# A deformable convolution on one core: loops written out, first phase and side work put in another order

**Trace summary.** The page is one execution under the profiler, slowest core; times in us unless marked ns, Lnnn a source line. Parts: engine busy times, 40 slices in busy tenths (PEclk is TensorE's granted clock), DMA queues, the critical chain, the costliest instruction groups (busy, mean ns, idle before and its releaser), DMA issues.

```text
span 3915.4 us, 63471 instructions
## 1 busy us (share of the span) xinstructions
PE 3551.5 (91%) x14830; PEld 2243.7 (57%) x14830; DVE 3164.4 (81%) x8651; ACT 2209.1 (56%) x4273; POOL 2812.5 (72%) x2600
## 2 busy tenths in 40 slices
PE   8999898998999889999899998998999888888888
PEld 6665565655655556565565565655655555555555
DVE  4588787877878778778788787877978888888887
ACT  4466564655556556555555565655656555555555
POOL 0477777777777778777777777777777776776775
PEclk9999999999999999999999999999999999999999
DMA  8799999999999999999999999999999999999997
GB/s 286 257 403 410 410 364 387 404 392 403 392 386 409 359 410 373 401 391 401 396 396 389 410 388 380 409 381 409 389 410 411 409 409 398 395 393 404 395 397 310
DMA packets 456643, 1518.82 MB, mean 388 GB/s; under 512 B 48729, under 2 KB 74329, under 8 KB 456025
## 3 DMA queue, kind: packets, MB, share of 16 engines
q0 software_dynamic: 373248, 1359.12, 88.0%
q1 hardware_dynamic: 83060, 156.79, 11.2%
HBM read 1399.51 MB, written 115.62 MB: 387 GB/s over the span
## 4 chain that ended last, share of the span: by engine, by line
issue 29%; DMA 28%; PE 24%; POOL 9%; DVE 6%; ACT 2%; POOLq 1%; SPq 1%; DVEq 0%; ACTq 0%
DMA corners<-corner_table,idx_cur 28%; PE acc L740 15%; POOL corners L371 9%; DVE val L589 4%; PE vt L729 3%; DVE corners L580 2%; PE zo L696 1%; PE zo L811 1%; PE acc L811 1%; PE xt L696 1%; ACT val L418 1%; POOLq L369 1%; ACT val_c L425 0%; DMA corner_table<-trow 0%; PE vt L798 0%
## 5 line engine op out<-in xcount | busy, mean ns | idle before, releaser
L371 POOL DMA_INDIRECT corners<-corner_table,idx_cur x2592 | 2810.5, 1084 | 1071.0 <-issue 805.7
L740 PE MATMUL acc<-val_c,w_cko 128*128 128x384 f32 x6912 | 2457.5, 501 | 7.9 <-ACT val_c L425 7.9
L580 DVE SCALAR_TENSOR_TENSOR corners<-corners,wts_cur 128x512 f32<-128x512 f32 x2592 | 1925.7, 743 | 442.5 <-DMA corners<-corner_table,idx_cur 251.4
L740 PEld LDWEIGHTS acc<-val_c,w_cko 128*128 128x128 f32 x6912 | 1292.3, 196 | 753.1 <-issue 77.5
L418 ACT ACTIVATE val<-corners,wts_cur 128x256 f32<-128x256 f32 x2592 | 1233.7, 507 | 825.6 <-DVE corners L580 673.7
L589 DVE SCALAR_TENSOR_TENSOR val<-corners,wts_cur,val 128x256 f32<-128x256 f32 x2592 | 1237.1, 477 | 201.2 <-ACT val L418 200.6
L729 PE MATMUL vt<-ident,val 128*128 128x128 f32 x5184 | 824.8, 282 | 331.1 <-DVE val L589 329.0
L425 ACT COPY val_c<-vt 128x768 f32<-128x768 f32 x864 | 689.8, 798 | 585.9 <-PE vt L729 583.4
L729 PEld LDWEIGHTS vt<-ident,val 128*128 128x128 f32 x5184 | 608.8, 143 | 678.2 <-DVE val L589 464.6
L595 DVE MEMSET breath<- 128x16 f32 x2592 | 186.6, 72 | 0.0
L430 ACT ACTIVATE out_sb<-acc,bn_bias,bn_scale 128x384 f32<-128x384 f32 x96 | 64.1, 667 | 198.9 <-PE acc L740 198.8
(11 more groups left out here) (76 smaller groups left out, 765.0 us busy)
## 6 DMA issues: line engine op xcount, KB each, us to landing
corner_table<-trow SPq DMA_DIRECT2D x48, 1536.0 KB, 14.1
corners<-corner_table,idx_cur POOLq DMA_INDIRECT x2592, 12.3
out<-out_sb SPq DMA_DIRECT2D x96, 384.0 KB, 8.7
xbuf<-in_x SPq DMA_DIRECT2D x60, 384.0 KB, 7.6
corners<-in_x SPq DMA_DIRECT2D x12, 768.0 KB, 9.8
xbuf<-in_x SPq DMA_DIRECT2D x3, 864.0 KB, 11.3
trow<-in_L_conv_w SPq DMA_DIRECT2D x2, 1152.0 KB, 12.0
xbuf<-in_x SPq DMA_DIRECT2D x3, 672.0 KB
```

Of the source, the lines that this page charges most:

```text
L371: nc.gpsimd.indirect_dma_start(out=corners[:, slot, j, :], out_offset=None, in_=tables[m], in_offset=bass.IndirectOffsetOnAxis(ap=idx_cur[ ...
L580: nc.vector.scalar_tensor_tensor(rows[:, :, 0, :], rows[:, :, 1, :], wts_cur[par][:, col:col + 1], rows[:, :, 0, :], ALU.mult, ALU.add).th ...
L740: mm = nc.tensor.matmul(acc[oh][:, 0:GPIX], w_cko[:, half * TAPS + tap, oh * P:(oh + 1) * P], val_c[s % 2][:, half, :], start=(tap == 0 an ...
```

**Timings so far.**

| | before |
|---|---|
| median of 3 runs | 3920.05 us (3915.66 to 3931.76) |
| the profiled execution's own time | 3917.99 us |
| its span | 3915.4 us |
| TensorE busy | 3551.5 us (91%) |
| VectorE busy | 3164.4 us (81%) |
| ScalarE busy | 2209.1 us (56%) |
| GpSimd busy | 2812.5 us (72%) |
| gathers' queue, share of 16 engines | 88.0% |
| HBM read, written | 1399.51 MB, 115.62 MB |
| granted TensorE clock, mean | 0.969 |

**Reference program.**

```python
def reference(x, w_off, b_off, w, gamma, beta, mean, var):
    # x (4, 256, 96, 96), w_off (27, 256, 3, 3), w (256, 256, 3, 3), all float32; K = 9, H = W = 96
    def _bilinear_sample(img, sy, sx):
        y0 = jnp.floor(sy)
        x0 = jnp.floor(sx)
        wy1 = sy - y0
        wx1 = sx - x0
        wy0 = 1.0 - wy1
        wx0 = 1.0 - wx1
        def gather(yi, xi):
            valid = (yi >= 0) & (yi < H) & (xi >= 0) & (xi < W)
            yc = jnp.clip(yi, 0, H - 1).astype(jnp.int32)
            xc = jnp.clip(xi, 0, W - 1).astype(jnp.int32)
            v = img[:, yc, xc]
            return v * valid[None].astype(img.dtype)
        return (gather(y0, x0) * (wy0 * wx0)[None] + gather(y0, x0 + 1) * (wy0 * wx1)[None]
                + gather(y0 + 1, x0) * (wy1 * wx0)[None] + gather(y0 + 1, x0 + 1) * (wy1 * wx1)[None])
    om = _conv3x3(x, w_off) + b_off[None, :, None, None]
    off_x = om[:, 0:K]
    off_y = om[:, K:2 * K]
    mask = jax.nn.sigmoid(om[:, 2 * K:3 * K])
    ...
    sy = off_y + ky[None, :, None, None] + gy[None]
    sx = off_x + kx[None, :, None, None] + gx[None]
    val = jax.vmap(_bilinear_sample)(x, sy, sx)
    val = val * mask[:, None]
    out = jnp.einsum('nckhw,ock->nohw', val, w.reshape(COUT, CIN, K))
    inv = gamma * jax.lax.rsqrt(var + EPS)
    out = out * inv[None, :, None, None] + (beta - mean * inv)[None, :, None, None]
    return jax.nn.relu(out)
```

**Patch.** All loops of all engines become straight programs with constants in place of loop registers. In the first phase two blocks are loaded ahead, three more behind the small inputs, and the rest two at a time behind each table write; the padding of the table is issued after the seventh block's write. The weights are turned four banks at a time beside the last steps of the first phase, and the second half of the last block's offsets is finished inside the first block of the main part. In the main part the side work is spread over all 18 steps, some of it into the next block; the VectorE spacers beside the coordinate steps and at the very end are left out, and the eviction of a group's first half waits for that half alone.

```diff
@@ -30,17 +30,20 @@
 WX1, WY, WX0 = range(FACTORS)
 MATH = 10
 
-TURN_AT = (0, 0, 2, 2, 4)
-COPY_AT = (2, 2, 4, 4, 6)
-DIFF_AT = (4, 6, 7, 8)
-CONV_AT = [(5, 5, 6, 7, 8, 8), (9, 10, 11, 12, 13, 14)]
-SHIFT_AT = (10, 16)
-SUM_AT = (10, 16)
-TAKE_AT = 13
-CARRY_AT = 17
-LATE_TAKE_AT = 1
-MASK_AT = 2
-COORDS_AT = 2
+TURN_AT = (0, 2, 4, 5, 6)
+TURN_IN = (0, 0, 0, 1, 0)
+COPY_AT = (2, 4, 6, 7, 8)
+DIFF_AT = (6, 8, 9, 10)
+CONV_AT = [(8, 8, 9, 10, 11, 12), (13, 14, 15, 16, 17, 17)]
+SHIFT_AT = 14
+SUM_AT = 14
+TAKE_AT = 17
+LATE_SHIFT_AT = 1
+LATE_SUM_AT = 1
+LATE_CARRY_AT = 2
+LATE_TAKE_AT = 4
+MASK_AT = 5
+COORDS_AT = 5
 NEXT_AT = 3
 IDX = TILES * TAPS
 WTS = IDX * FACTORS
...
@@ -180,11 +183,15 @@
         transposed = sem("transposed")
         evicted = sem("evicted")
         multiplied = sem("multiplied")
+        half_summed = sem("half_summed")
         acc_free = sem("acc_free")
         out_free = sem("out_free")
         stored = [sem(f"stored{i}") for i in range(GROUPS)]
 
         W_BANKS = HALVES * TAPS // 2
+
+        def w_after(q):
+            return range(max(0, 4 * (q - (2 * BPI - 5))), min(W_BANKS, 4 * (q - (2 * BPI - 6)))) if q > 2 * BPI - 6 else ()
 
         block = ctx.enter_context(nc.Block())
 
...
@@ -308,7 +315,7 @@
             sp.sem_inc(out_free, 1)
             sp.dma_start(woff_raw, w_off.rearrange("o c a b -> o c (a b)")).then_inc(loaded_conv, 16)
             sp.dma_start(ident[:, :], ident_in).then_inc(loaded_conv, 16)
-            for i in range(3):
+            for i in range(2):
                 load_block(i)
             sp.dma_start(sel[:, :], sel_in).then_inc(loaded_sel, 16)
             sp.dma_start(boff[:, :], b_off.rearrange("(a n) -> a n", a=1).broadcast_to([P, NOFF])).then_inc(loaded_small, 16)
@@ -317,12 +324,15 @@
             for j, v in enumerate((gamma, beta, mean, var)):
                 sp.dma_start(bn[:, j, :], v.rearrange("(h p) -> p h", p=P),
                              allow_slow_non_contiguous=True).then_inc(loaded_small, 16)
-            for i in range(3, BPI):
+            for i in range(2, 5):
                 load_block(i)
             sp.wait_ge(filled, 1)
-            pad_table(0)
             for i in range(BPI):
                 write_table(0, i, i % 2)
+                for k in range(5 + 2 * i, min(7 + 2 * i, BPI)):
+                    load_block(k)
+                if i == BPI // 2:
+                    pad_table(0)
                 if i > 0:
                     free_rows(0, i, i % 2)
             for h in range(HALVES):
@@ -355,7 +365,7 @@
                 for par in range(2):
                     pool.wait_ge(table_written[par], 8 * BPI * (m + 1))
                 pool.wait_ge(edge_written, 16 * (m + 1))
-                with pool.Fori(0, BPI // 2) as pair:
+                for pair in range(0, BPI // 2):
                     for par in range(2):
                         b = pair * 2 + (m * BPI + par)
                         pool.wait_ge(cur_ready, b + 1)
...
@@ -425,10 +434,11 @@
                 nc.scalar.copy(val_c[s % 2][:, :, :], vt[s % 2][:, :, 0:GPIX]).then_inc(evicted, 1)
 
             def finish_group(b, h):
-                act.wait_ge(multiplied, b * TRIPLES + (TAPS * (h + 1) + 2))
+                act.wait_ge(half_summed, b * GROUPS + (h + 1))
                 act.wait_ge(out_free, b * GROUPS + (h + 1))
                 nc.scalar.activation(out_sb[h][:, 0, :], acc[0][:, 0:GPIX], ACT.Relu,
                                      bias=bn_bias[:, 0:1], scale=bn_scale[:, 0:1])
+                act.wait_ge(multiplied, b * TRIPLES + (TAPS * (h + 1) + 2))
                 nc.scalar.activation(out_sb[h][:, 1, :], acc[1][:, 0:GPIX], ACT.Relu,
                                      bias=bn_bias[:, 1:2], scale=bn_scale[:, 1:2]).then_inc(acc_free, 1)
 
@@ -443,11 +453,13 @@
                 evict(b, s)
                 for v in range(VISITS):
                     if with_a and s == COPY_AT[v]:
-                        copy_rows(b + BPI, par, v, t_bank, 0)
-                if with_a and s in SHIFT_AT:
-                    shift_partials(b + BPI, SHIFT_AT.index(s), z_bank[SHIFT_AT.index(s)])
-                if with_a and s == CARRY_AT and not (last_a and par == 1):
-                    carry_rows(b + BPI, par)
+                        copy_rows(b + BPI, par, v, t_bank[TURN_IN[v]])
+                if with_a and s == SHIFT_AT:
+                    shift_partials(b + BPI, 0, z_bank[0])
+                if left and s == LATE_SHIFT_AT:
+                    shift_partials(b + (BPI - 1), 1, z_bank[1])
+                if left and s == LATE_CARRY_AT and not last_a:
+                    carry_rows(b + (BPI - 1), 1 - par)
                 if left and s == MASK_AT:
                     sigmoid(b + (BPI - 1))
 
@@ -480,32 +492,25 @@
             copy_first(1)
             act.wait_ge(setup_step, 1)
             nc.scalar.activation(bn_t[:, 1, :], bn_t[:, 0, :], ACT.Sqrt).then_inc(bn_root, 1)
-            for q in range(2 * BPI):
+            for q in range(2 * BPI - 1):
                 shift_partials(q // 2, q % 2, z_first[q % 2])
                 if q >= 2 and q % 2 == 0:
                     sigmoid(q // 2 - 1)
                 if q + 2 < BPI:
                     copy_first(q + 2)
-            sigmoid(BPI - 1)
-            for k in range(W_BANKS):
-                act.wait_ge(w_turned, k + 1)
-                nc.scalar.copy(w_cko[:, 2 * k:2 * k + 2, :].rearrange("p g o -> p (g o)"),
-                               w_bank[k % 4]).then_inc(w_copied, 1)
-            act.wait_ge(x_loaded[0], 32)
-            nc.scalar.copy(xbuf[1][:, :, 0:2 * W], xbuf[0][:, :, PIX:PIX + 2 * W]).then_inc(carried, 1)
+                for k in w_after(q):
+                    act.wait_ge(w_turned, k + 1)
+                    nc.scalar.copy(w_cko[:, 2 * k:2 * k + 2, :].rearrange("p g o -> p (g o)"),
+                                   w_bank[k % 4]).then_inc(w_copied, 1)
             act.wait_ge(setup_done, 1)
             first_product(0, 0, 0)
             step_b(0, 0, 0, False, False)
-            stage_b(0, 0, True, False, False)
-            stage_b(1, 1, True, True, False)
-            with act.Fori(1, (BLOCKS - BPI) // 2 - 1) as pair:
+            for pair in range(0, (BLOCKS - BPI) // 2):
                 for par in range(2):
                     stage_b(pair * 2 + par, par, True, True, False)
-            for par in range(2):
-                stage_b(BLOCKS - BPI - 2 + par, par, True, True, False, last_a=True)
-            stage_b(BLOCKS - BPI, 0, False, True, False)
+            stage_b(BLOCKS - BPI, 0, False, True, False, last_a=True)
             stage_b(BLOCKS - BPI + 1, 1, False, False, False)
-            with act.Fori((BLOCKS - BPI) // 2 + 1, BLOCKS // 2 - 1) as pair:
+            for pair in range((BLOCKS - BPI) // 2 + 1, BLOCKS // 2 - 1):
                 for par in range(2):
                     stage_b(pair * 2 + par, par, False, False, False)
             stage_b(BLOCKS - 2, 0, False, False, False)
@@ -601,10 +606,13 @@
                             lerp(b, par, s + 1, j)
                         elif not last:
                             lerp(b + 1, 1 - par, 0, j)
-                        if left and s >= COORDS_AT and TRI * (s - COORDS_AT) + j < MATH:
-                            coordinate(b + (BPI - 1), TRI * (s - COORDS_AT) + j)
+                        step = TRI * (s - COORDS_AT) + j
+                        spaced = left and 0 <= step < MATH
+                        if spaced:
+                            coordinate(b + (BPI - 1), step)
                         mix(b, par, s, j)
-                        give_way((TRI * s + j) % 9)
+                        if not spaced and not (last and s > TRIPLES - RING):
+                            give_way((TRI * s + j) % 9)
                     if with_a and s in DIFF_AT:
                         difference(b + BPI, par, DIFF_AT.index(s))
                     if with_a and s == TAKE_AT:
@@ -664,19 +672,14 @@
                     take_block(0, 0)
                 if q + 2 < BPI:
                     all_differences(q + 2)
-            take_offsets(BPI - 1, 1, z_first[1])
-            for k in range(MATH):
-                coordinate(BPI - 1, k)
             for j in range(TRI):
                 lerp(0, 0, 0, j)
-            stage_b(0, 0, True, False, False)
-            stage_b(1, 1, True, True, False)
-            with dve.Fori(1, (BLOCKS - BPI) // 2) as pair:
+            for pair in range(0, (BLOCKS - BPI) // 2):
                 for par in range(2):
                     stage_b(pair * 2 + par, par, True, True, False)
             stage_b(BLOCKS - BPI, 0, False, True, False)
             stage_b(BLOCKS - BPI + 1, 1, False, False, False)
-            with dve.Fori((BLOCKS - BPI) // 2 + 1, BLOCKS // 2 - 1) as pair:
+            for pair in range((BLOCKS - BPI) // 2 + 1, BLOCKS // 2 - 1):
                 for par in range(2):
                     stage_b(pair * 2 + par, par, False, False, False)
```

(77 more changed lines are left out.)

**Estimate beforehand.** The prediction took DMA traffic to bound the kernel, at 405 to 410 GB/s. From 3920 us it took 77 for loops, 15 for the first phase and 8 for side work and spacers: 3820 us, range 3770 to 3880.

**Outcome.** Run time went down by 2.2%.

| | before | after |
|---|---|---|
| median | 3917.86 us (4 runs, 3914.36 to 3931.76) | 3831.95 us (4 runs, 3829.43 to 3832.29) |
| ratio to before, 95% interval | | 0.9777 [0.9763, 0.9791] |
| span of the profiled execution | 3915.4 us | 3830.5 us |
| TensorE, VectorE busy | 3551.5, 3164.4 us | 3480.5, 3198.7 us |
| gathers' queue, share of 16 engines | 88.0% | 89.0% |

The kernel is 86 us faster. Line by line with the rows of before: the page's DMA line answers to the earlier trace rows.

A forecast was written before the change was run, and what follows sets the result against it.

The forecast's parts named there:

- The bound: Whole kernel: DMA traffic of 1518.82 MB sets the pace wherever all engines run, at 405 to 410 GB/s.
- The path: Loop ends: stops hold up products and mixes that give corner buffers back, gathers run dry, DMA dips, losing 4.9 us.
- The loops, 77 us: Main loops written out: about 21 jumps x 4.9 = 103 us lost, three quarters regained, 77 us; table-write dips stay.
- Which engine: Stops without a releaser, 600 to 2940 us: ScalarE 14 times, 125.6 us in total; VectorE 15 times, 72.1 us.
- The first phase, 15 us: First 200 us: table write ahead of most loads, weight turning under it, regains 15 of 67 us lost.
- Side work and spacers, 8 us: Spreading the side work and dropping some VectorE spacers gains 8 us.
- The other side: Straight programs stop 9 us per block for their own instructions: 24 x 4.9 us more lost, about 4030 us; slower 0.06.

**Why the prediction was right.**

The main cause: at the jump back of their loops VectorE stood for about 4.8 us and ScalarE for up to 9 us, and the gathers then failed to keep the DMA queues full, in the last image at once, in images 0 to 2 mostly some 15 to 55 us later, while VectorE caught up. With only these two engines' loops written out the kernel before went from 3914.7 to 3837.5 us, and with all five engines' loops from 3913.4 to 3836.1 us, against 3832.0 us for the whole change (the kernel before took 3913.4, 3914.7 and 3917.9 us in its three sets of runs).

- **The bound.** The forecast held that the DMA traffic bounds the kernel, at 405 to 410 GB/s. It does: the bytes stayed (1518.82 and 1519.18 MB), the mean rate rose from 388 to 397 GB/s, and the time lost to queues below 408 GB/s (each 5 us window's shortfall, summed) fell from 121 to 35 us between the first 200 and the last 75 us. That is the 86 us gained. In that part 592 of the 712 windows of 5 us after carry 405 GB/s or more, and none above 421. TensorE, busy for 91% of the span in both, is not the bound: in the chain of work that ended last it has 6% after and the DMA 45%.
- **The path.** The forecast had the stop hold up the products and mixes that give corner buffers back, so that the gathers run dry. In the last image it is so: VectorE stops for 4.67 us, GpSimd waits 4.91 us for a buffer, and the rate falls to 285 GB/s in that stretch; 19 of the 121 us were lost there. In images 0 to 2, which lost the other 102 us, the queues stay full through the stops: at one of them the rate is 410 and 413 GB/s from 645 to 655 us while GpSimd waits 5.82 us for a buffer, and it falls to 295 to 330 GB/s from 670 to 685 us, where GpSimd waits at most 0.5 us at a time but single gathers take up to 4.29 us, VectorE has no pause (5.00 of 5 us), and TensorE's granted clock is 1.00 (the 2.4 GHz level). Of the 102 us, 2 fall between 10 us before and 15 us behind the end of VectorE's stop and 78 in the 40 us after that. So the cause was as forecast, but for the greater part late buffers by themselves did not lower the rate. They may have used up the transfers in hand, so that slower gathers showed: with all loops written out gathers of 2.04 us occur too (at 658.4 and 662.2 us), and the rate stays at 410 GB/s. That a VectorE without pauses is what lengthens these gathers fits what spacers did in another variant (last section), but neither was tested in the kernel before.
- **The loops, 77 us.** The forecast took the loss of one dip, 4.9 us, times 21 jumps, and three quarters of that. Written out alone, the loops gave 77 us. The agreement to the microsecond is luck: the quarter that was taken off for table writes was a guess, the dip that was priced is one of the last image, where the course is another, and there were fewer jumps. VectorE's two loops jump back 16 + 3 = 19 times and ScalarE's 15 + 3 = 18 times; that many stops are in the traces (ScalarE's with VectorE's loops written out). Table writes do lower the rate: with all loops written out 22 of the 37 us still lost in the middle part lie between 5 us before and 15 us behind the issue of a table write, in about a fifth of the time.
- **Which engine.** The forecast named ScalarE's 9 us stops first and VectorE's 4.8 us second, and gave neither a share of the gain. Measured, VectorE's loops alone gave 40.5 us and ScalarE's alone 17.5 us. Seen from the kernel with neither stop (3837.5 us), VectorE's stops alone cost 58 us (3895.9), ScalarE's alone 35 us (3872.9), and both 76 us (3913.4), less than the 94 us of the two: they end some 14 us apart in the same turn (637.55 and 651.70 us) and may partly cover each other. In the last image VectorE's stop does the harm: with it alone 19 us are lost there, as before, and the rate falls to 254 GB/s at a turn; with ScalarE's alone 5 us are lost, with neither 8, and the rate stays at 409 GB/s at that turn.
- **The first phase, 15 us: the mis-sized term.** The forecast gave the earlier table write and the moved weight turning 15 of the 67 us lost in the first 200 us. They gave nothing there: 66 us were lost before and 67 after. The rate of the first 200 us is 291 and 250 GB/s after, 286 and 260 before, and 47 GpSimd instructions are issued by 200 us in both. The first gathers go out at 103.4 us in place of 105.7, but they refill the buffers that still hold image 0, and they wait for TensorE's convolutions to release them: GpSimd waited 33.9 us for these before and 38.5 us (32.7 + 5.8) after. From 140 to 150 us TensorE is busy without a break and the DMA moves 2 GB/s, as it moved none before. A stretch that waits for TensorE gains nothing from loads in another order.
- **Side work and spacers, 8 us.** (A spacer is the 0.07 us memset behind a mix.) With the loops written out alone the kernel took 3836.1 us, with the whole change 3832.0 us: the rest, the first phase included, gave 4 us by the medians, by ratios whose intervals overlap (0.9807 and 0.9777). That it is worth more than nothing is not shown by these. With loops and spacers back, the rest of the change was 7.5 us faster than the kernel before (0.9982 [0.9965, 0.9998]), which fits a few microseconds.
- **The other side.** The feared case, straight programs that stop for their own instructions, did not come: VectorE and ScalarE show no long idle time without a releaser in any kernel in which their loops are written out. In the kernel after GpSimd alone stands that way, three times for 2.7 to 4.8 us behind 200 us.

Where the 4.8 or 9 us of a jump come from is shown in part. "Advanced Engine Details and Errata" of the Trainium skill, section Control Flow Timing, gives about 51 ns for a branch and about 108 ns for a compare and branch. The stops here are 4.67 us and 8.91 us at single turns, so those figures do not cover what the engine stands for at a loop's end; the measurement decides. What the trace of the kernel before does show is a fetch of instructions in every stop. Here is the end of one of VectorE's, and the DMA view's line of the instruction queue between 635.4 and 635.6 us:

```profile
637.55 0.75 DVE L580 SCALAR_TENSOR_TENSOR corners<-corners,wts_cur 128x512 f32<-128x512 f32 x1 [4.71 <-issue]
```

```profile
q14 instruction: 1, 0.01, 10.3%
```

In each of VectorE's 19 stops such a packet of 8 KB starts 2.05 to 2.09 us before the engine's next instruction; in each of ScalarE's 15 stops of 9 us one starts 6.4 to 6.6 us and a second 1.6 us before it. So the engines seem to stand until the instructions behind the jump have come, ScalarE for two fetches in a row. A packet itself takes 0.3 to 0.4 us; what the rest of a stop is, no run shows. The straight kernel fetches as well (279 packets after, 335 before) and has no such stops.

**What to carry to other kernels.**

Look for idle time without a releaser on the engines that hand buffers back, and see whether it comes once per turn of a loop; write out the loops of those engines first, since here two of five gave all that the loops gave, and judge a stop by what it does to the queue, not by its own length: the longer stop cost less, and most of the loss came 15 to 55 us behind the stop. When a queue's rate is what bounds a kernel, add up the time it ran below its full rate, stretch by stretch: that sum gave the place of every difference here. A small edit that does nothing in one arrangement may cost a lot in another: the kernel without the spacers was no slower beside straight programs, and beside loops leaving them out cost 64 us.

**What the runs showed of the hardware that was not expected.**

VectorE can hold up GpSimd's gathers. With loops and without the spacers beside the coordinate steps, VectorE ran without a gap after a stop, and 16 gathers took 6.6 to 7.5 us in place of 0.94 us on GpSimd. Each of them ended 0.92 to 0.95 us after VectorE's next spacer of 0.07 us, as if it had begun only there, and the rate at one of them was 111 GB/s, so it was not a full queue that held it. In the kernel after, 21 gathers of 3.2 to 3.5 us end in the same way, 0.85 to 0.87 us after a spacer. Spacers behind every mix took the kernel from 3971.1 to 3907.2 us. "SBUF — State Buffer" of the Trainium skill, section "SBUF: two separate sides", says that VectorE and GpSimd share a pair of ports under an exclusive lock, which some kinds of VectorE instruction take for their whole length, and that a DMA issued by GpSimd then waits for its descriptors while the DMA engines sit idle. The trace agrees in kind, with these 7.5 us; but they span 13 to 16 VectorE instructions, and the page has the lock held for one. That the lock is the reason, and why four gathers of 9.3 to 10.9 us remained with the spacers, no run here shows.
